# An attention layer with a quantised feed-forward layer: steps of the maxima in another order, TensorE's order finer, z and its rounding later, setup moved between engines

## The chip, the cores and the metric
One core of a Trainium2 chip. The metric is device time in microseconds. The kernel before took 703.73 us, the median of 3 runs (701.5 to 705.04).

## The reference
For 16 batches of x (512 x 128, fp32), with C = 128, 16 heads of width 8, one k and one v shared by all heads:

```python
n = layernorm(x)
q, (k, v) = (n @ Wc_down) @ Wq_up, (n @ Wc_down) @ Wkv_up
att = softmax(causal(q k^T / sqrt(8)))            # 16 heads x 512 x 512
x = x + (att @ v) @ Wc_proj
n = layernorm(x)
x_int = clip(round(n / scale), -127, 127)
x = x + (x_int * scale) @ (ternary_weight - 1).T + bias
```

## The kernel before, in words
The work is a pipeline over batches. A turn `it` works at four batches at once: stage Q (layer norm, q and k in three bf16 parts) for batch it, stage M (row maxima of the scores) for it-1, stage B (scores, exponentials, causal masks, products with v) for it-2 and, from slot 10 on, for it-1, and stage C (projection, second layer norm, rounding, feed-forward, store) for it-3. Turns run from -1 to 18; turns 3 to 11 are a loop of three passes over three turns, the others are written out. SyncE, TensorE, ScalarE, VectorE and GpSimd each have a `turn` function with a fixed order by hand, and wait on each other by semaphores. Each engine does its own list strictly in order.

A turn has 12 slots (`SLOTS`), a slot 4 places for maxima. In a slot TensorE does the scores of one unit (4 or 2 chunks of 512 columns, `scores`, L355), the products of the unit two slots back (`products`, L382), four places' steps of the maxima (`maxima`, L404) and at most one set of small matmuls on the bank `aux_ps` (transposes, projections). Unit u is the pair (head group u // 3, kind u % 3): kind 0 has the first key block, kind 1 the second and fourth, kind 2 the third. At slot s < 10 the scores are those of unit s+2 of batch it-2.

Three score banks: a chunk's matmul waits until the exponential three chunks back is done (L365). Three banks of maxima: step k waits until VectorE has reduced step k-3 (L408). One bank `pv_ps`: the first product of units 0 and 6 waits until ScalarE has copied the bank (L386, L533). The products of a unit wait for GpSimd's masks (L384, L798), which wait for all exponentials of that unit (L800).

A step of the maxima is the tile pair (2g, 2g+1) for g < 8, or one tile i from 16 to 31; a tile is one matmul of 32*(i//2+1) columns. A half turn has 24 steps, first the 8 pairs by rising width, then the 16 single tiles by rising width. `step_places` (L52) lays them on the 24 places of a half by the middle of their cost, columns plus 130, so that a place may hold none, one, two or three.

Beside that, in a full turn: ScalarE copies pv_ps at the start of slots 0 and 6, scales z at slot 6 (L549, after the exponentials; it needs the second layer norm), and xn at slots 7 and 8 (L556, two tiles each; it needs the first layer norm). GpSimd does masks in each slot first, then k2 and kf in slot 2, q2 and q3 in slot 3, the small arithmetic of the next batch's layer norm in slot 4 (`small_ln1`), that of the second layer norm in slot 5 (`normalise2`), rounds z in slot 7 (`round_z`, L817) and adds the bias in slot 8 (L862). VectorE, at (slot, place), reduces the steps of the place and then does what stands at it: the clip z_lo at (8,2), which waits for `z_rounded`, z_hi at (9,0), xq at (9,2). TensorE transposes xq in slot 10.

Setup: GpSimd makes the identities, small constants, one_hot and above (L747 to L758), and after the first layer norm the constant rows of the three k_rows (L760). SyncE moves one_hot and above into all three buffers at turn 0, waits for them, and then moves keys and queries.

## Time and profile before

| | before |
|---|---|
| median of 3 runs | 703.73 us |
| profiled execution, its own time | 703.06 us |
| its span, first to last instruction | 701.4 us |
| mean granted TensorE clock | 0.966 |
| busy: TensorE, VectorE, GpSimd, ScalarE | 598.4, 494.5, 468.8, 456.8 us |
| first matmul of the maxima | 39.45 us |
| one turn | 38.27 us |

A busy time is the sum over an engine's instructions. A timeline row gives the start and the length of a group of like instructions, and in brackets how long the engine had been idle and which instruction of which engine released it. A matmul's length is modelled, so the distance between starts says more than the length. A window row gives length, busy time by engine, and the granted clock (1.00 is 2.4 GHz, 0.50 is 1.2 GHz).

### The profile page before, as it was taken

Reading aid. Unit: us, or ns where it says so; the run is one execution under the profiler, and the core shown is the slowest. Engines: PE = TensorE matmul, PEld = TensorE weight load, DVE = VectorE, ACT = ScalarE, POOL = GpSimd, SP = SyncE. Lnnn points to the kernel's source line nnn. Section 1 sums busy time; section 2 is a strip of 40 time slices with the busy share of each in tenths; the row PEclk is TensorE's granted clock in tenths of the full one; section 3 lists DMA queues with packets and bytes.
Section 4 is the critical chain, followed back from the end, with each engine's and each line's share of the span. In section 5 each row is a group of like instructions: output and inputs, shape, how many; then the busy total and the mean of one; then the engine's idle time right before and its main releaser. Section 6 shows DMA issues by size and latency. Waiting matters only on the chain.

```text
span 701.4 us, 16077 instructions
## 1 busy us (share of the span) xinstructions
PE 598.4 (85%) x4808; PEld 325.0 (46%) x4808; DVE 494.5 (71%) x1245; ACT 456.8 (65%) x894; POOL 468.8 (67%) x657
## 2 busy tenths in 40 slices
PE   1468989898988989899898989898989989998851
PEld 1224445555554545555454545455555545554321
DVE  3166867787876778787787877787878888878222
ACT  2203767776767677776668677777768687666741
POOL 8421756768687576768586776768686876757642
PEclk9995999999998999999999999999999999999995
DMA  6323040404022040404122130404032221310100
GB/s 158 87 66 94 11 118 5 126 19 125 20 81 67 14 115 19 127 18 124 25 61 69 36 109 22 124 17 125 21 89 56 59 68 28 88 33 2 33 16 15
DMA packets 82377, 43.70 MB, mean 62 GB/s; under 512 B 29136, under 2 KB 82192, under 8 KB 82192
## 3 DMA queue, kind: packets, MB, share of 16 engines
q1 hardware_dynamic: 81216, 42.34, 23.0%
q8 instruction: 45, 0.74, 0.4%
q10 hardware_dynamic: 1072, 0.27, 0.2%
q14 instruction: 44, 0.36, 0.2%
HBM read 8.66 MB, written 4.19 MB: 18 GB/s over the span
## 4 chain that ended last, share of the span: by engine, by line
PE 40%; POOL 16%; ACT 16%; issue 11%; SPq 9%; DMA 3%; DVE 3%; ACTq 0%; POOLq 0%; DVEq 0%
PE pv_ps L392 13%; ACT probs L528 10%; PE max_ps L417 10%; POOL probs L805 7%; PE score_ps L370 5%; SPq L282 4%; DMA q_rows<-m_parts 3%; POOL ln L774 3%; ACT z L554 3%; SPq L310 2%; PE score_ps L373 2%; ACT y_raw L533 2%; PE aux_ps L463 2%; PE aux_ps L452 2%; PE score_ps L377 2%
## 5 line engine op out<-in xcount | busy, mean ns | idle before, releaser
L615 DVE TENSOR_REDUCE neg_max<-max_ps 128x1 f32<-128x352 f32 (+15 forms) x768 | 376.0, 525 | 145.4 <-PE max_ps L417 143.9
L528 ACT ACTIVATE probs<-score_ps 128x512 f32<-128x512 f32 x640 | 344.7, 604 | 88.7 <-PE score_ps L370 69.2
L805 POOL TENSOR_SCALAR_AFFINE_SELECT probs<-probs 128x512 f32<-128x512 f32 x256 | 280.3, 1107 | 158.6 <-ACT probs L528 158.3
L417 PE MATMUL max_ps<-k_max,q_rows 104*128 104x32 bf16 (+15 forms) x1024 | 243.6, 304 | 17.6 <-DVE neg_max L615 10.1
L392 PE MATMUL pv_ps<-probs,v_ones 128*32 128x512 f32 (+3 forms) x2048 | 179.8, 446 | 14.3 <-ACT y_raw L533 10.6
L417 PEld LDWEIGHTS max_ps<-k_max,q_rows 104*128 104x128 bf16 x1024 | 122.6, 148 | 137.4 <-DVE neg_max L615 80.1
L370 PE MATMUL score_ps<-q_rows,k_rows 107*128 107x512 bf16 x256 | 88.8, 389 | 24.5 <-ACT probs L528 19.9
L392 PEld LDWEIGHTS pv_ps<-probs,v_ones 128*32 128x32 f32 x2048 | 47.5, 109 | 80.1 <-issue 60.0
L373 PE MATMUL score_ps<-q_rows,k_rows 107*128 107x384 bf16 x256 | 78.3, 333 | 0.3 <-ACT probs L528 0.3
L554 ACT ACTIVATE z<-x,ln 128x128 f32<-128x128 f32 x64 | 26.4, 483 | 56.4 <-POOL ln L813 56.4
L374 PE MATMUL score_ps<-q_rows,k_rows 107*128 107x128 bf16 x256 | 56.3, 220 | 0.0
L377 PE MATMUL score_ps<-q_rows,k_rows 107*128 107x256 bf16 x256 | 42.1, 276 | 7.2 <-issue 5.7
L370 PEld LDWEIGHTS score_ps<-q_rows,k_rows 107*128 107x128 bf16 x256 | 25.1, 101 | 40.4 <-ACT probs L528 28.0
L562 ACT ACTIVATE xn<-xa,ln 128x128 f32<-128x128 f32 x64 | 28.0, 500 | 16.1 <-POOL ln L780 16.1
L373 PEld LDWEIGHTS score_ps<-q_rows,k_rows 107*128 107x128 bf16 x256 | 26.6, 104 | 24.5 <-ACT probs L528 14.6
L533 ACT COPY y_raw<-pv_ps 128x512 f32<-128x512 f32 x32 | 33.6, 1052 | 5.4 <-issue 4.4
L774 POOL TENSOR_TENSOR ln<-ln,half_neg 128x4 f32<-128x4 f32 x32 | 32.5, 1017 | 2.7
L377 PEld LDWEIGHTS score_ps<-q_rows,k_rows 107*128 107x128 bf16 x256 | 21.7, 99 | 25.6 <-ACT probs L528 10.8
L374 PEld LDWEIGHTS score_ps<-q_rows,k_rows 107*128 107x128 bf16 x256 | 25.5, 99 | 10.3 <-issue 0.5
L863 POOL TENSOR_TENSOR x1b<-x,bias_sb 128x512 f32<-128x512 f32 x16 | 25.3, 1583 | 0.0
L837 POOL TENSOR_SCALAR k<-k_r,part_col 72x512 bf16<-72x512 f32 x16 | 11.1, 691 | 17.2 <-DVE k_r L667 17.2
L459 PE MATMUL aux_ps<-ident,xn 128*128 128x128 f32 x64 | 11.1, 301 | 13.1 <-ACT xn L562 13.1
(86 smaller groups left out, 542.3 us busy)
## 6 DMA issues: line engine op xcount, KB each, us to landing
q_rows<-q SPq DMA_DIRECT2D x144, 128.0 KB
xa<-in_L_attn_x_dram SPq DMA_DIRECT2D x16, 256.0 KB, 4.9
xr<-in_L_attn_x_dram SPq DMA_DIRECT2D x16, 256.0 KB, 5.0
out_dram<-o_sb SPq DMA_DIRECT2D x16, 256.0 KB, 2.3
k_max<-kf SPq DMA_DIRECT2D x16, 144.0 KB
k_max<-kf SPq DMA_DIRECT2D x16, 108.0 KB
q_rows<-one_hot SPq DMA_DIRECT2D x3, 512.0 KB, 6.7
q_rows<-m_parts SPq DMA_DIRECT2D x96, 8.0 KB, 2.4
```

The source lines that it names most:

```text
L370: s = pe.matmul(bank, kr[0:K_S, 0:128], q_rows[ring][0:K_S, 4 * hq + n, :], start=True, stop=True)
L373: pe.matmul(bank[:, :, 0:24], kr[0:K_S, 128:256], queries(n, 1), start=True, stop=True)
L374: s = pe.matmul(bank[:, :, 24:32], kr[0:K_S, 384:512], queries(n, 3), start=True, stop=True)
L377: s = pe.matmul(bank[:, 256 * e:256 * e + 256], kr[0:K_S, 256:384], queries(2 * n + e, 2), start=True, stop=True)
L392: s = pe.matmul(places(pv_ps[32 * r:32 * r + 32, :])[:, :, 8 * j:NTILE], v[:, j, hq % 2, :], heads[:, r, :, at:at + NTILE - 8 * j], start= ...
L417: s = pe.matmul(max_ps[:, k % 3, n * width:n * width + width], half[:, i:8 * T:NTILE], k_max[ring][0:K_MAX, n64, PAIR * second:PAIR * seco ...
L528: act.activation(probs[kind][:, 512 * n:512 * n + 512], score_ps[:, (ring + chunk) % 3], ACT.Exp, scale=SCALE).then_inc(exp_done, 1)
L533: act.copy(by_place(y_raw[:, pair, :]), places(pv_ps[:, :])).then_inc(pv_copied, 1)
L554: act.activation(z[:, n, :], x1[:, n, :], ACT.Identity, bias=ln2[:, 3, n:n + 1], scale=ln2[:, 4, n:n + 1]).then_inc(z_done, 1)
L615: dve.tensor_reduce(neg_max[:, p, tiles[0]:tiles[0] + n], src, AX_X, ALU.max, negate=True).then_inc(max_done, 1)
L774: pool.tensor_tensor(ln[:, 2, :], ln[:, 0, :], half_neg[:, :], ALU.pow).then_inc(step, 1)
L805: pool.affine_select(out=v, in_=v, compare_op=ALU.is_ge, fill=0.0, base=0, pattern=[[0, 4], [1, TQ], [TQ, 8]], channel_multiplier=-1).then ...
```

## The change
- The steps of the maxima are three by three: a single tile from the wide end, a pair from the narrow end, the next single tile. Each of the 48 places has one step.
- TensorE's parts of a slot are generators. It takes a score chunk, a tile, a score chunk, a tile, the products, then tile, score, tile, one small matmul, score, small matmul, tile, small matmul, tile, small matmul, and what is left. A chunk of kind 2 comes in two halves with other work between.
- ScalarE's z moves from slot 6 to slot 7, two scalings after two exponentials, twice. Two of xn move from slot 7 to slot 5.
- GpSimd's round_z moves from slot 7 to slot 8, behind the masks of slot 8, and the bias from 8 to 7. VectorE's z_lo, z_hi and xq move to (8,3), (9,1), (9,3).
- Setup: one_hot, above, the rows of k_rows and v_ones are VectorE's; GpSimd makes only a 32x32 triangle. SyncE moves the first buffer's constants at its start, the others after the first queries.

```diff
 
-STEPS = [(p, g, tiles) for p in range(2)
-         for g, tiles in [(g, (2 * g, 2 * g + 1)) for g in range(8)] + [(i // 2, (i,)) for i in range(16, NTILE)]]
+
+STEPS = [(p, tiles[0] // 2, tiles) for p in range(2) for n in range(NTILE // 4)
+         for tiles in ((NTILE - 1 - 2 * n,), (2 * n, 2 * n + 1), (NTILE - 2 - 2 * n,))]
 NSTEP = len(STEPS)
-def step_places():
...
+assert NSTEP == 4 * SLOTS
+PLACES = [[k] for k in range(NSTEP)]
...
+            def move_constants(n):
+                sp.dma_start(q_rows[n][R_MASK:R_MASK + PAIR],
+                             one_hot[:, :].rearrange("p (h t) -> p h t", h=1).broadcast_to([PAIR, H, T])).then_inc(hot_moved, 16)
+                sp.dma_start(k_max[n][R_MASK:R_MASK + PAIR], above[:, :, :]).then_inc(hot_moved, 16)
...
+                    if isinstance(it, int) and it < RING:
+
+                        sp.wait_ge(rows_set, 3 * (it + 1))
+                    move_keys(sp, it, ring)
...
+                if isinstance(it, int) and it == 0:
+                    for n in range(1, RING):
+                        move_constants(n)
...
             sp.dma_start(xa[:, 0], tokens(x[0])).then_inc(x_loaded, 16)
+            sp.wait_ge(const_set, N_CONST)
+            move_constants(0)
...
+                        pe.matmul(bank[:, 0:256], kr[0:K_S, 256:384], queries(2 * n, 2), start=True, stop=True)
+                        yield
+                        pe.matmul(bank[:, 256:512], kr[0:K_S, 256:384], queries(2 * n + 1, 2),
+                                  start=True, stop=True).then_inc(score_ready, 1)
...
+            def turn_input(it):
+                wait(pe, xn_done, (it + 2) * NT)
+                aux_wait(it, "Qtr")
+                for n in range(NT):
+                    s = pe.transpose(aux_ps[:, 128 * n:128 * n + 128], xn[:, n, :], ident[:, :])
+                    if n == NT - 1:
+                        s.then_inc(aux_filled, 1)
+                    yield
+
+            def make_queries(it):
+                aux_wait(it, "Qq")
+                pe.matmul(aux_ps[:, :], wdq[:, :], xnT[:, :], start=True, stop=True).then_inc(aux_filled, 1)
+                yield
...
+            def maxima(b, ring, slot):
+
+                for k in range(4 * slot, 4 * slot + 4):
...
-                    s.then_inc(max_ready, 1)
+                        if n == len(tiles) - 1:
+                            s.then_inc(max_ready, 1)
+                        yield
...
+                    steps, tiles, extra = iter(()), iter(()), iter(())
...
-                    next(steps, None)
-                    next(steps, None)
                     if m:
-                        maxima(it - 1, rm, 4 * slot)
-                    if b:
-                        products(it - 2, rb, slot)
-                    if m:
-                        maxima(it - 1, rm, 4 * slot + 1)
-                    next(steps, None)
-                    if m:
-                        maxima(it - 1, rm, 4 * slot + 2)
-                    next(steps, None)
+                        tiles = maxima(it - 1, rm, slot)
                     if slot == 0 and c:
-                        turn_products(it, it - 3, 1, "Yb")
+                        extra = turn_products(it, it - 3, 1, "Yb")
+                    if slot == 1 and q:
...
+                    if slot == 2 and q:
+                        extra = make_queries(it)
...
+                        extra = turn_input(it)
...
+                    if slot == 0 and isinstance(it, int) and 1 <= it <= RING:
+                        pe.wait_ge(hot_moved, 16 * N_HOT * (1 if it == 1 else RING))
+                        pe.wait_ge(rows_set, 3 * it)
+                    next(steps, None)
+                    next(tiles, None)
+                    next(steps, None)
+                    next(tiles, None)
+                    if b:
+                        products(it - 2, rb, slot)
+                    next(tiles, None)
+                    next(steps, None)
+                    next(tiles, None)
+                    next(extra, None)
+                    next(steps, None)
+                    next(extra, None)
+                    next(tiles, None)
+                    next(extra, None)
+                    next(tiles, None)
+                    next(extra, None)
+                    for _ in itertools.chain(steps, tiles, extra):
+                        pass
+
+                    if slot == 9 and isinstance(it, int) and it == 0:
...
+            def scale_input(it):
+
+
+                wait(act, z_rounded, it - 3)
+                wait(act, ln2_step, (it - 2) * 5)
+                for n in range(NT):
+                    act.activation(z[:, n, :], x1[:, n, :], ACT.Identity,
+                                   bias=ln2[:, 3, n:n + 1], scale=ln2[:, 4, n:n + 1]).then_inc(z_done, 1)
+                    yield
+                    steps, extra = iter(()), iter(())
                     if slot < B_FROM and b:
-                        exps(it - 2, (ring - 2) % RING, UNITS - B_FROM + slot)
+                        steps = exps(it - 2, (ring - 2) % RING, UNITS - B_FROM + slot)
                     if slot >= B_FROM and m:
-                        exps(it - 1, (ring - 1) % RING, slot - B_FROM)
+                        steps = exps(it - 1, (ring - 1) % RING, slot - B_FROM)
+                    if slot == 7 and c:
+                        extra = scale_input(it)
+                    for some in (steps, extra, steps, extra):
+                        next(some, None)
+                        next(some, None)
...
-                    if slot == 6 and c:
-
-                        wait(act, z_rounded, it - 3)
-                        wait(act, ln2_step, (it - 2) * 5)
-                        for n in range(NT):
-                            act.activation(z[:, n, :], x1[:, n, :], ACT.Identity,
-                                           bias=ln2[:, 3, n:n + 1], scale=ln2[:, 4, n:n + 1]).then_inc(z_done, 1)
-                    if slot in (7, 8) and on(it, has_next):
+                    if slot in (5, 8) and on(it, has_next):
 
                         if not isinstance(it, int) or it >= 0:
                             wait(act, aux_filled, aux_use(it - 1, "Qtr") + 1)
                         wait(act, ln1_step, (it + 2) * 4)
-                        for n in ((0, 1), (2, 3))[slot - 7]:
+                        for n in (0, 1) if slot == 5 else (2, 3):
                             act.activation(xn[:, n, :], xa[:, (ring + 1) % RING, n, :], ACT.Identity,
                                            bias=ln1[:, 3, n:n + 1], scale=ln1[:, 2, n:n + 1]).then_inc(xn_done, 1)
...
+            dve.memset(above[:, :, :], 0.0).then_inc(const_set, 1)
+            dve.wait_ge(const_set, 1)
+            dve.wait_ge(pool_set, POOL_SET)
...
+            def set_up_rows():
+                for n in range(RING):
+
+                    dve.memset(k_rows[n][64:96, :], 0.0).then_inc(rows_set, 1)
+                    dve.memset(k_rows[n][96:128, :], 1.0).then_inc(rows_set, 1)
+                    dve.wait_ge(rows_set, 3 * n + 2)
+                    dve.memset(k_rows[n][96:R_M, :], 0.0).then_inc(rows_set, 1)
...
+                    if isinstance(it, int) and it == FIRST_TURN and at == (3, 1):
+                        set_up_rows()
...
-                    if at == (8, 2) and c:
+                    if at == (8, 3) and c:
                         wait(dve, z_rounded, it - 2)
...
-                    if at == (9, 0) and c:
+                    if at == (9, 1) and c:
...
-                    if at == (9, 2) and c:
+                    if at == (9, 3) and c:
...
+            done(pool.memset(tri[:, :], 0.0))
+            keep(tri[:, :], ALU.is_ge, NEG, 0, [[-1, PAIR]], 1)
+            assert count[0] == POOL_SET
...
-                        set_up_rows()
...
                     if slot == 7 and c:
+                        pool.tensor_tensor(x1b[:, :, :], x1[:, :, :],
+                                           bias_sb[:, :].rearrange("p (a c) -> p a c", a=1).broadcast_to([128, NT, C]),
+                                           ALU.add).then_inc(x1b_done, 1)
+                    if slot == 8 and c:
 
                         if not isinstance(it, int) or it > 3:
                             wait(pool, aux_free, aux_use(it - 1, "Cffn") + 1)
                         round_z(it - 3)
-                    if slot == 8 and c:
-                        pool.tensor_tensor(x1b[:, :, :], x1[:, :, :],
-                                           bias_sb[:, :].rearrange("p (a c) -> p a c", a=1).broadcast_to([128, NT, C]),
-                                           ALU.add).then_inc(x1b_done, 1)
```

## Rows read from the trace of the kernel before

**Rows 1.** The page: span, and busy time (share of the span) with instructions of TensorE.
```profile
span 701.4 us, 16077 instructions
...
PE 598.4 (85%) x4808; PEld 325.0 (46%) x4808; DVE 494.5 (71%) x1245; ACT 456.8 (65%) x894; POOL 468.8 (67%) x657
```

**Rows 2.** View by windows, one undisturbed turn.
```profile
core 0: us, PE busy (x) PEld busy (x) DVE busy (x) ACT busy (x) POOL busy (x), PEclk, DMA share, GB/s
499.00:537.30 38.30, 35.66 (x303) 19.89 (x301) 31.07 (x78) 28.30 (x57) 28.34 (x39) 1.00 0.25 66
```

**Rows 3.** Timeline of TensorE: start, us, line, operation, names, shape, xcount [idle before, releaser].
```profile
467.33 0.33 PE L373 MATMUL score_ps<-q_rows,k_rows 107*128 107x384 bf16 x1
...
478.93 0.39 PE L417 MATMUL max_ps<-k_max,q_rows 104*128 104x512 bf16 x1
479.16 0.60 PE L377 MATMUL score_ps<-q_rows,k_rows 107*128 107x256 bf16 x4
...
480.38 0.31 PE L417 MATMUL max_ps<-k_max,q_rows 104*128 104x64 bf16 x2 [0.54 <-DVE neg_max L615]
480.82 1.06 PE L392 MATMUL pv_ps<-probs,v_ones 128*32 128x512 f32 x8
...
487.10 0.39 PE L370 MATMUL score_ps<-q_rows,k_rows 107*128 107x512 bf16 x1 [1.19 <-ACT probs L528]
487.32 0.60 PE L401 MATMUL aux_ps<-ident,y_raw 128*128 128x128 f32 x4
...
505.60 0.33 PE L373 MATMUL score_ps<-q_rows,k_rows 107*128 107x384 bf16 x1
```

**Rows 4.** Timeline of GpSimd in the same turn.
```profile
470.52 2.12 POOL L805 TENSOR_SCALAR_AFFINE_SELECT probs<-probs 128x512 f32<-128x512 f32 x2 [2.18 <-ACT probs L528]
...
480.24 0.20 POOL L780 TENSOR_TENSOR ln<-ln 128x4 f32<-128x4 f32 x1
...
489.62 0.63 POOL L820 TENSOR_SCALAR z_up<-z 128x512 f32<-128x512 f32 x1
491.28 2.31 POOL L805 TENSOR_SCALAR_AFFINE_SELECT probs<-probs 128x512 f32<-128x512 f32 x2 [1.03 <-ACT probs L528]
```

**Rows 5.** Timeline of ScalarE in the same turn.
```profile
479.66 1.02 ACT L533 COPY y_raw<-pv_ps 128x512 f32<-128x512 f32 x1
...
484.91 1.65 ACT L554 ACTIVATE z<-x,ln 128x128 f32<-128x128 f32 x4 [3.33 <-POOL ln L813]
...
488.38 0.87 ACT L562 ACTIVATE xn<-xa,ln 128x128 f32<-128x128 f32 x2
489.15 2.06 ACT L528 ACTIVATE probs<-score_ps 128x512 f32<-128x512 f32 x4
```

**Rows 6.** View of waits, whole span: engine, line, waited for: us, times, longest.
```profile
ACT z L554 <- POOL ln L813: 56.4, 16, 6.6
```

**Rows 7.** Timeline of VectorE in that turn, then its groups by form.
```profile
490.59 0.42 DVE L691 TENSOR_SCALAR z_lo<-z_up 128x512 f32<-128x512 f32 x1
...
L615 DVE TENSOR_REDUCE neg_max<-max_ps 128x1 f32<-128x384 f32 x64 | 34.9, 547 | 2.1 <-PE max_ps L417 1.8
...
L696 DVE SCALAR_TENSOR_TENSOR xq<-z_lo,z_hi 128x512 bf16<-128x512 f32 x16 | 16.2, 1013 | 0.1
```

**Rows 8.** End of the kernel: TensorE's timeline after its longest wait, and that window.
```profile
670.33 0.39 PE L370 MATMUL score_ps<-q_rows,k_rows 107*128 107x512 bf16 x1 [2.80 <-ACT probs L528]
...
670.70:674.10 3.40, 3.40 (x22) 1.61 (x20) 1.38 (x4) 2.31 (x6) 1.68 (x2) 0.50 0.00 0
```

**Rows 9.** Timeline of the setup, all engines.
```profile
0.94 0.82 DVE L588 MEMSET v_ones<- 128x256 f32 x3 [0.94 <-PEq L880]
...
6.21 3.71 POOL L753 MEMSET above<- 32x4352 bf16 x1
...
6.73 3.28 DVE L679 TENSOR_SCALAR wt_b<-wt_i 128x128 bf16<-128x128 int32 x1
...
13.36 0.19 POOL L771 TENSOR_SCALAR ln<-mv 128x4 f32<-128x4 f32 x1
...
39.45 2.63 PE L417 MATMUL max_ps<-k_max,q_rows 104*128 104x32 bf16 x16 [6.71 <-DMA q_rows<-q]
```

More of the change, by code:

```diff
@@ new lines, in make_keys, with make_values @@
+            def make_keys(it):
+                aux_wait(it, "Qk")
+                pe.matmul(aux_ps[0:KV, :], wdkv[:, :], xnT[:, :], start=True, stop=True).then_inc(aux_filled, 1)
+                yield
+            def make_queries(it):
+                aux_wait(it, "Qq")
+                pe.matmul(aux_ps[:, :], wdq[:, :], xnT[:, :], start=True, stop=True).then_inc(aux_filled, 1)
+                yield
+            def make_values(it):
+                aux_wait(it, "Qv")
+                for n in range(NT):
+                    s = pe.matmul(aux_ps[:, 16 * n:16 * n + 16], k_r[64:KV, 128 * n:128 * n + 128],
+                                  ident[64:KV, 64:KV], start=True, stop=True)
+                    if n == NT - 1:
+                        s.then_inc(aux_filled, 1)
+                    yield
@@ new lines, in turn_rounded, with feed_forward @@
+            def turn_rounded(it):
+                wait(pe, xq_done, it - 2)
+                aux_wait(it, "Ctr")
+                for n in range(NT):
+                    s = pe.transpose(aux_ps[:, 64 * n:64 * n + 64].bitcast(BF16), xq[:, n, :], ident_b[:, :])
+                    if n == NT - 1:
+                        s.then_inc(aux_filled, 1)
+                    yield
+            def feed_forward(it):
+                aux_wait(it, "Cffn")
+                for n in range(NT):
+                    s = pe.matmul(aux_ps[:, 128 * n:128 * n + 128], xqT[:, 128 * n:128 * n + 128], wt_T[:, :],
+                                  start=True, stop=True)
+                    if n == NT - 1:
+                        s.then_inc(aux_filled, 1)
+                    yield
@@ L479, in turn @@
-                    if slot == 11 and c:
-                        aux_wait(it, "Cffn")
-                        for n in range(NT):
-                            s = pe.matmul(aux_ps[:, 128 * n:128 * n + 128], xqT[:, 128 * n:128 * n + 128], wt_T[:, :],
-                                          start=True, stop=True)
-                        s.then_inc(aux_filled, 1)
-                    if slot == 6 and q:
-                        aux_wait(it, "Qv")
-                        for n in range(NT):
-                            s = pe.matmul(aux_ps[:, 16 * n:16 * n + 16], k_r[64:KV, 128 * n:128 * n + 128],
-                                          ident[64:KV, 64:KV], start=True, stop=True)
-                        s.then_inc(aux_filled, 1)
+                        extra = project(it)
```

167 lines of the change are left out of this document (67 added, 100 removed).

## The prediction

> **What bounds the kernel now.** I read first the page's busy times [rows 1]: TensorE is busy 598.4 of 701.4 us, no other engine over 71%. The profiled execution took 703.06 us, 1.7 us more than its span and 0.7 us under the median of 703.73 us, so the sum below is made on 703.06 and needs no correction. Then one undisturbed turn in the view by windows [rows 2]: in 38.3 us TensorE is busy 35.66 us, VectorE 31.07, ScalarE 28.30, GpSimd 28.33. Three full engines take turns on short queues, so a busy share doesn't say what ends a turn; the order of events does, and I follow it in the timeline of one turn. The first score of slot 2 starts at 467.33, the same one a turn later at 505.60 [rows 3]: the period is 38.27 us. I count from 467.33, call it T, and take four places.
>
> At T+3.2 (470.52) GpSimd starts the masks of slot 2, and from there it has no gap: masks, k2/kf, masks, q2/q3, masks, and the small layer norm of the next batch, whose last product ends at 480.24+0.20 = 480.44, that is 9.92 us later [rows 4]. GpSimd is then about a slot behind the others. The products of slot 6 start at T+13.5 (480.82), after ScalarE's copy of pv_ps at 479.66 [rows 3, 5]. The second layer norm ends just before 484.91; ScalarE stood 3.33 us for it, then did the four scalings z (1.65 us) in one piece, and TensorE, which is only three score banks ahead, waited 1.19 us for the next exponential until 487.10 [rows 3 to 5]. Over the span that is ScalarE's wait for the layer norm, 56.4 us in 16 times [rows 6]. The last exponential of slot 8 ends at 489.15+2.06 = 491.21. GpSimd had rounded z before it (489.62 to 490.25), and VectorE clips it at 490.59 without a wait [rows 4, 5, 7].
>
> **The change, part by part, for a turn.**
>
> Steps of the maxima. 64 matmuls and 48 reductions stay; each third step is now a narrow pair between two wide singles, widths per three steps 1024-64n plus 64(n+1), so every three have 1088 columns. VectorE's reductions cost what they cost before (a 384-wide one 0.55 us [rows 7]); only their order changes. It takes away the burst of small steps at the middle of a turn, where TensorE stood 0.54 us [rows 3]. But that wait lies just ahead of the wait for the copy of pv_ps, in slot 6, and is swallowed by it. I put the gain at 0; its bounds are 0 and 0.7 us.
>
> TensorE's order. Nothing is added in work. Small matmuls between large ones gain only where a weight load stands bare. I bound it by 0 and 0.5 us a turn (the four transposes of a set, 0.60 us as modelled [rows 3], would have to become nearly free to give more) and value it at 0.3. But the fourth score now comes after the extra matmuls. In slot 2 that is Qq, two passes over 512 columns, about as long as the eight of the products (1.06 us as modelled [rows 3]), less a tile that formerly stood ahead of that score, so the last exponential of slot 2, and with it GpSimd's chain, starts about 0.5 us later; in slot 1 the same holds for k1, on which Qq's bank waits (0.3 us more). Bounds 0 and 1.2 us; I take 0.8.
>
> xn from slots 7 and 8 to 5 and 8. The two scalings of slot 5 (0.87 us [rows 5]) need the small layer norm of that turn, which GpSimd ends 9.92 us after it began slot 2, at T+3.2+0.8+9.9 = T+13.9. ScalarE is a queue: behind them stands the copy of pv_ps (1.02 us), behind this the exponentials of slot 6, and for the copy waits the first product of slot 6. So it starts at 13.9+0.87+0.95+0.15 = T+15.9 instead of T+13.5: +2.4 us. TensorE arrives there at about T+12 and stands 3.9 us. If the layer norm came in time this would be +0.9 at most.
>
> z from slot 6 to slot 7, two scalings, two exponentials, two scalings. The wait of 1.19 us on TensorE and a later small one (0.25 us) go. From the products of slot 6 to the last exponential of slot 8 were 491.21-480.82 = 10.4 us. Now: TensorE 2.5 us to finish slot 6, 0.5 to the first exponential of slot 7, and ScalarE 2.05+1.65+2.05 us [rows 5] for the exponentials of two slots with z between: 8.8 us. That is -1.6 us.
>
> Rounding from GpSimd's slot 7 to slot 8, behind the masks of slot 8. This is the step that decides. The masks of slot 8 wait for all four exponentials of slot 8. Then two masks 2.12 to 2.31 us and the rounding 0.63 us [rows 4]: z_up is there 2.9 us after the last exponential. VectorE asks for it after the last reduction of slot 8 (place 8,3; one place later than before), and all later reductions stand behind it in its queue. TensorE has three banks of maxima, so it may run on to the step (9,3), which waits for the reduction of (9,0). Released: 2.9, clip 0.42, reduction of (9,0) 0.55, handshake 0.1 = 4.0 us after the exponential. Left to itself TensorE would reach that step 1.5 us after it: its last score of slot 8 precedes that exponential's end by 0.25+0.59+0.2, and between lie a tile and all but 0.4 us of slot 9 (2.5 us). It stands 2.5 us. Nothing hides it, since scores, products and tiles are one queue.
>
> The clips. VectorE has z_hi (estimated at 0.8 us, between the 0.42 of z_lo and the 1.01 of xq) and xq (1.01 us [rows 7]) to do beside four more reductions of about 0.5 us each while it catches up: xq is ready 3.9 us after z_lo ended, and the transposes of xq in slot 10 wait for it some 1.0 us. A slot of TensorE is the sum of its parts, from start to start in the timeline: products 1.0, 1.0 or 0.6 us (kinds 0, 1, 2; 480.82 is a set of kind 0), four score chunks 0.87 or two 0.44 (the four half chunks at 479.16), the maxima 0.60 to 0.76 (512 columns 0.23, from 478.93 to 479.16), and the extra matmuls 0.22 to 0.86, with 0.2 us for going to the products and back [rows 3]. That makes slot 10 2.8, slot 11 2.4, slot 0 2.7, slot 1 3.4, slot 6 3.1, slot 9 2.5 us. From the release of (9,3) to the next slot 2: 0.4 + slot 10 2.8+1.0 + slot 11 2.4 + slot 0 2.7 and its wait for the copy of pv_ps (0.95 estimated; the like wait in slot 6 is 0.54 and 0.3 now) + slot 1 3.4 = 13.7 us. With the 4.0: 17.7 us, where now 505.60-491.21 = 14.4 us lie. That is +3.3 us.
>
> Turn: +2.4 -1.6 +3.3 = +4.1, less 0.3 for the interleaving = +3.8 us; 42.1 instead of 38.27 us.
>
> The clock. After a wait of 2.80 us at the end of the kernel TensorE's granted clock was 0.50 for 3.4 us: TensorE, started again at 670.33, was at the lower of its two levels, 1.2 instead of 2.4 GHz [rows 8]. The new wait of 3.9 us is longer. At half the clock 3.4 us of work cost 1.7 us more, and here that work (slot 6) leads to the exponentials. Bounds: never, 0; each turn, 1.7 us and 1.0 more after the second wait. Most waits between 1.2 and 1.5 us didn't bring it down, so I take one turn in two: +0.8 us.
>
> Setup. VectorE builds the tables now, and GpSimd doesn't make them ahead of the first layer norm, which GpSimd came to at 13.36, straight from its tables [rows 9]. A fill of 32x4352 took GpSimd 3.71 us; by three fills of 256 columns in 0.82 us it would be 4.6 on VectorE. With four copies (1.2 us, like rows of that width) and the statistics (1.3 us) the layer norm starts at 0.9+3.7+1.2+1.3 = 7.2 to 8.1 us. From there to the first maxima at 39.45 the chain is the same: -5.2 us, bounds -2 and -6.5. Only one third of the constants is moved ahead of the keys; the other four transfers fall between turns, under SyncE's idle time. The rows k_rows and v_ones on VectorE (about 6 us) end before it is asked for k_r.
> The Trainium skill (SBUF — State Buffer, "Two separate sides") says that VectorE in some modes and GpSimd lock one port pair, the loser blocked for the whole instruction. The trace agrees: the conversion of the ternary weights on VectorE, 128 columns, took 3.28 us while GpSimd's fill ran [rows 9]. By that rule the fill on VectorE could hold GpSimd's small constants up, and the setup would give 3 us less.
>
> **Sum.** 12 turns have all stages (it 3 to 14): 12x(3.8+0.8) = 55. Turns 15 and 16 have no xn but the rounding: 2x2.5 = 5. Turn 2 has xn alone: 1.5. Setup -5.2. Turn 17 has no maxima: 0. 703.06+56 = 759; I say 760.
>
> **The rivals.**
> A, forecast, both waits open, 760 us (own range 735 to 788): 0.67.
> B, only the rounding wait decides, because the layer norm comes in time for slot 5 (GpSimd less behind). Turn +2.1: 12x2.1+5-5 = +25, 728 us. For it: ScalarE now ends slot 5 only 0.7 us ahead of the layer norm. Against: GpSimd has no gap in that stretch. 0.13.
> C, the clock falls in every turn: 12x(3.8+2.7)+5+1.5-5 = +80, 783 us, up to 795. 0.07.
> D, faster: the rounding's lateness is absorbed, since TensorE isn't what a turn ends on there. Then what remains is the gain: 1.19+0.25 us of z, 0.54 us and the half microsecond beside it around the middle, 2.5 us in 14 turns = 35, and 5 of setup: 663 us. It decides if the step (9,3) is reached later than 4.0 us after slot 8's last exponential. Against: it is reached after 1.5. For it: VectorE is idle 7 us a turn. 0.11.
> E, only the setup moves anything (both effects even out): 698 to 703 us. 0.02.
>
> From no change a measurement tells about 0.5%, 3.5 us. Faster: D and most of E, 0.12. Same: 0.02. Slower: A, B, C, 0.86. The range 724 to 792 holds A and C almost whole and most of B, and leaves out D.
>
> **What would show it.** VectorE's clip z_lo waits about 2.5 to 4 us for z_up in every full turn, and the maxima's matmul of place (9,3) about 2.5 us for VectorE. ScalarE's xn waits for the layer norm, TensorE's first product of slot 6 for the copy 3 us or more. ScalarE's z no longer waits for the layer norm. Granted clock 0.50 in stretches of the loop. First maxima at about 34 us. A period near 42.5 us. The forecast is wrong if the period is under 38.3 us, and its central step if z_lo finds z_up ready.

## The result, and the profile after

The changed kernel takes 826.35 us (median of 4 runs, 825.13 to 828.23), where the kernel before took 702.62 us on the same chip: ratio 1.176, 95% interval 1.172 to 1.180. It is 124 us slower. I had forecast slower, but 57 us of it: 760 us, with a range up to 792 us that doesn't hold the measured time.

The page of the kernel after, which answers to [rows 1], with the slices of the granted clock (40 equal slices of the span, in tenths of full speed):

```profile
span 823.4 us, 16064 instructions
...
PE 667.9 (81%) x4808; PEld 355.5 (43%) x4808; DVE 507.7 (62%) x1259; ACT 466.9 (57%) x894; POOL 447.3 (54%) x638
...
PEclk9959797989979798698888979898898979989895
```

TensorE has the same 4808 matmuls and is busy 69.5 us longer. So of the 122 us by which the span is longer, more than half is the same work done slower, and the rest is mostly waiting. The row of the clock dips all along. The waits (view of waits, whole span; engine, line, waited for: us in total, times, longest):

```profile
PE max_ps L486 <- DVE neg_max L699: 55.7, 47, 3.2
DVE z_lo L777 <- POOL z_up L889: 52.0, 16, 6.3
...
PE pv_ps L392 <- ACT y_raw L597: 47.4, 30, 4.1
...
ACT xn L625 <- POOL ln L849: 25.9, 15, 7.2
...
ACT z L591 <- POOL ln L882: 7.4, 3, 6.6
```

z no longer waits for the layer norm (7.4 us in 3 times, [rows 6] had 56.4 in 16). In its place VectorE's clip waits for the rounding, TensorE's maxima for VectorE, and xn for the small layer norm, as the prediction named them.

One turn on TensorE (timeline: start, us, instruction, [idle before, releaser]), to be laid beside [rows 3]. The first score of slot 2 starts at 505.18 and 552.90, a period of 47.7 us instead of 38.27:

```profile
487.24 0.27 PE L427 MATMUL aux_ps<-ident,xn 128*128 128x128 f32 x1
490.62 0.36 PE L486 MATMUL max_ps<-k_max,q_rows 104*128 104x352 bf16 x1 [3.11 <-DVE neg_max L699]
...
505.18 0.22 PE L372 MATMUL score_ps<-q_rows,k_rows 107*128 107x128 bf16 x1
...
518.65 0.23 PE L486 MATMUL max_ps<-k_max,q_rows 104*128 104x32 bf16 x1 [0.43 <-DVE neg_max L699]
521.15 1.06 PE L392 MATMUL pv_ps<-probs,v_ones 128*32 128x512 f32 x8 [2.27 <-ACT y_raw L597]
...
526.63 1.94 PE L392 MATMUL pv_ps<-probs,v_ones 128*32 128x384 f32 x16
...
552.90 0.22 PE L372 MATMUL score_ps<-q_rows,k_rows 107*128 107x128 bf16 x1
```

TensorE stands 3.11 us ahead of the tile of place (9,3) and 2.27 us ahead of the products of slot 6 (it had stood 0.43 us for a reduction just before). The line at 526.63 is the one that I had not reckoned with: sixteen products in 1.94 us, while the same sixteen take 1.07 us elsewhere. The view by windows shows why (PE busy, PEld, DVE, ACT, POOL with their instructions, then the granted clock):

```profile
491.97:495.38 3.41, 3.41 (x25) 1.55 (x18) 2.30 (x5) 1.60 (x4) 0.00 (x0) 0.50 0.00 0
495.40:522.60 27.20, 23.34 (x192) 12.79 (x190) 19.64 (x53) 18.45 (x34) 18.80 (x26) 1.00 0.17 43
522.70:529.50 6.80, 6.80 (x34) 3.59 (x34) 2.27 (x6) 2.44 (x5) 2.80 (x8) 0.50 0.69 180
529.50:536.00 6.50, 5.62 (x48) 3.23 (x46) 3.92 (x9) 5.76 (x12) 4.66 (x5) 1.00 0.12 24
```

Behind each of the two waits TensorE runs at a granted clock of 0.50, the lower of its two levels (1.2 instead of 2.4 GHz): 3.4 us in slots 9 and 10, 6.8 us in slots 6 and 7. In both stretches it is busy without a gap, so all that work is on the path. It is so from turn 3 to turn 14, 9.6 to 15.1 us at 0.50 from one slot 6 to the next; in the earlier turns most of it is one stretch of 10.2 us from slot 6 on. In the kernel before the turn shown was at 1.00 throughout [rows 2], and only two of its full turns have a low stretch, of 6.8 and 3.4 us.

The other engines in that turn, answering to [rows 4, 5, 7]; first GpSimd's timeline, then ScalarE's, then VectorE's:

```profile
488.15 0.62 POOL L889 TENSOR_SCALAR z_up<-z 128x512 f32<-128x512 f32 x1
488.73 1.09 POOL L874 TENSOR_SCALAR_AFFINE_SELECT probs<-probs 128x512 f32<-128x512 f32 x1
...
509.36 2.12 POOL L874 TENSOR_SCALAR_AFFINE_SELECT probs<-probs 128x512 f32<-128x512 f32 x2 [2.24 <-ACT probs L581]
...
519.08 0.20 POOL L849 TENSOR_TENSOR ln<-ln 128x4 f32<-128x4 f32 x1
```

```profile
483.80 2.09 ACT L581 ACTIVATE probs<-score_ps 128x512 f32<-128x512 f32 x4
...
519.31 0.88 ACT L625 ACTIVATE xn<-xa,ln 128x128 f32<-128x128 f32 x2 [1.00 <-POOL ln L849]
520.10 1.00 ACT L597 COPY y_raw<-pv_ps 128x512 f32<-128x512 f32 x1
...
531.41 2.09 ACT L581 ACTIVATE probs<-score_ps 128x512 f32<-128x512 f32 x4
```

```profile
488.81 1.29 DVE L777 TENSOR_SCALAR z_lo<-z_up 128x512 f32<-128x512 f32 x1 [2.91 <-POOL z_up L889]
```

The layer norm ends at T+14.1 (519.28 with T = 505.18), behind it xn, then the copy, then the products at T+15.97. The last exponential of slot 8 ends at 485.89, two masks and the rounding follow, and z_lo starts at 488.81. It takes 1.29 us where it took 0.42 [rows 7]: a mask of GpSimd runs beside it, from 488.73 to 489.82. The Trainium skill (SBUF — State Buffer, "Two separate sides") says that VectorE, in some of its modes, and GpSimd share one port pair, and that whichever comes second is blocked until the other's instruction is over. This row agrees.

### The profile page after: what moved, and what is told of

The parts are those of the page before. It is cut to its first block, busy times and chain, and to the rows that moved or that the text cites. A ratio compares the mean times of both kernels' runs of the same rounds, so it can differ in the third digit from the quotient of the medians.

```text
span 823.4 us, 16064 instructions
## 1 busy us (share of the span) xinstructions
PE 667.9 (81%) x4808; PEld 355.5 (43%) x4808; DVE 507.7 (62%) x1259; ACT 466.9 (57%) x894; POOL 447.3 (54%) x638
## 4 chain that ended last, share of the span: by engine, by line
PE 46%; POOL 17%; issue 13%; ACT 13%; DVE 6%; SPq 2%; DMA 1%; ACTq 1%; POOLq 0%; DVEq 0%
PE pv_ps L392 15%; PE max_ps L486 11%; POOL probs L874 9%; PE score_ps L368 7%; ACT probs L581 5%; PE aux_ps L445 4%; ACT y_raw L597 3%; DVE neg_max L699 3%; POOL ln L843 2%; PE aux_ps L434 2%; PE aux_ps L401 1%; PE score_ps L373 1%; POOL z_up L889 1%; DVE z_lo L777 1%; ACT xn L625 1%
## 5 line engine op out<-in xcount | busy, mean ns | idle before, releaser
L699 DVE TENSOR_REDUCE neg_max<-max_ps 128x1 f32<-128x512 f32 (+15 forms) x768 | 383.5, 527 | 205.8 <-PE max_ps L486 198.3
L486 PE MATMUL max_ps<-k_max,q_rows 104*128 104x512 bf16 (+15 forms) x1024 | 310.7, 319 | 64.0 <-DVE neg_max L699 55.7
L392 PE MATMUL pv_ps<-probs,v_ones 128*32 128x512 f32 (+3 forms) x2048 | 202.2, 495 | 49.7 <-ACT y_raw L597 47.4
L486 PEld LDWEIGHTS max_ps<-k_max,q_rows 104*128 104x128 bf16 x1024 | 144.8, 145 | 219.1 <-issue 103.5
L368 PE MATMUL score_ps<-q_rows,k_rows 107*128 107x512 bf16 x256 | 106.3, 442 | 0.0
L777 DVE TENSOR_SCALAR z_lo<-z_up 128x512 f32<-128x512 f32 x16 | 19.8, 1239 | 52.0 <-POOL z_up L889 52.0
L376 PE MATMUL score_ps<-q_rows,k_rows 107*128 107x256 bf16 x128 | 36.2, 283 | 5.4 <-issue 5.3
L445 PEld LDWEIGHTS aux_ps<-ident,k_r 16*128 16x128 f32 x128 | 29.5, 303 | 18.9 <-issue 15.8
L378 PE MATMUL score_ps<-q_rows,k_rows 107*128 107x256 bf16 x128 | 36.8, 287 | 0.0
L445 PE MATMUL aux_ps<-ident,k_r 16*128 16x16 f32 x128 | 34.3, 369 | 1.4 <-DVE q_r L755 1.4
L368 PEld LDWEIGHTS score_ps<-q_rows,k_rows 107*128 107x128 bf16 x256 | 28.4, 111 | 15.5 <-issue 8.1
L372 PEld LDWEIGHTS score_ps<-q_rows,k_rows 107*128 107x128 bf16 x256 | 27.1, 106 | 9.7 <-ACT probs L581 3.7
```

The lines of the kernel that those rows point to most:

```text
L368: pe.matmul(bank, kr[0:K_S, 0:128], q_rows[ring][0:K_S, 4 * hq + n, :], start=True, stop=True).then_inc(score_ready, 1)
L372: pe.matmul(bank[:, :, 24:32], kr[0:K_S, 384:512], queries(n, 3), start=True, stop=True)
L378: pe.matmul(bank[:, 256:512], kr[0:K_S, 256:384], queries(2 * n + 1, 2), start=True, stop=True).then_inc(score_ready, 1)
L392: s = pe.matmul(places(pv_ps[32 * r:32 * r + 32, :])[:, :, 8 * j:NTILE], v[:, j, hq % 2, :], heads[:, r, :, at:at + NTILE - 8 * j], start= ...
L445: s = pe.matmul(aux_ps[:, 16 * n:16 * n + 16], k_r[64:KV, 128 * n:128 * n + 128], ident[64:KV, 64:KV], start=True, stop=True)
L486: s = pe.matmul(max_ps[:, k % 3, n * width:n * width + width], half[:, i:8 * T:NTILE], k_max[ring][0:K_MAX, n64, PAIR * second:PAIR * seco ...
```

## Experiments

What stood to be told apart: do the two waits make the 124 us, by their length or by the clock behind them; what does the rest of the change (steps, finer order, z, setup) cost or bring. Ratios are to runs of the kernel before on the same chip; spans and periods are from the profiles.

**The clock, in the kernel after.** Work that nobody needs, put where TensorE comes to stand. In both runs one transpose of xn in slot 9 is repeated 24 times, in turns 2 to 14. In slot 6, just ahead of the wait, a_fill repeats a 32-column tile 30 times and a_fillw a 512-column tile ten times, in turns 3 to 15:

```diff
-                    s = pe.transpose(aux_ps[...], xn[:, n, :], ident[:, :])
+                    for _ in range(24 if n == 1 and full(it) else 1):
+                        s = pe.transpose(aux_ps[...], xn[:, n, :], ident[:, :])
...
-                        s = pe.matmul(max_ps[...], ...)
+                        for _ in range(30 if k == HALF + 1 and n == 0 and full(b) else 1):   # a_fillw: 10 if k == HALF
+                            s = pe.matmul(max_ps[...], ...)
```

> The changed kernel with useless work added: in turns 2 to 14 one 32-column tile ahead of slot 6's products is done 30 times and one transpose of slot 9, ahead of the late tile, 24 times (each writes the same values again). Both lie in TensorE's two long waits. Theory CLOCK: of the 9.5 us by which a turn grew, about 5 come from stretches at granted clock 0.50 (10.2 us of 47.7 in a turn) that the two waits of 2.25 and 3.11 us bring on. Kept busy, TensorE keeps its clock: the stretches of 0.50 inside the loop go, a turn is 42.5 to 44 us, the whole 755 to 780 us, with some 690 more matmuls. Rival ORDER: the finer order of TensorE itself is slow (bare weight loads, more changes between kinds of matmuls) and the low clock costs nothing, since the other engines set the pace then: the time stays at 826 us or rises by up to 10.

Measured 820.8 us, 1.169 (1.163 to 1.176): almost nothing came back. In the turn shown TensorE stands only 0.45 and then 0.61 us in slot 6, but the thirty 32-column matmuls didn't keep the clock there. In most turns the low time is as long as before the filling, 10.2 us, now in one stretch from slot 6 on; a period at 0.89 (window of a_fill):

```profile
440.00:488.00 48.00, 45.33 (x360) 26.50 (x359) 31.57 (x79) 29.33 (x57) 27.80 (x39) 0.89 0.20 54
```

> As a_fill, but the useless work of slot 6 is wide: the 512-column tile ahead of the products is done 10 times (2.2 us) instead of a 32-column tile 30 times; slot 9's 24 transposes stay. a_fill lost the stretch at 0.50 after slot 9 but kept one of 10.2 us from slot 6 on. If it is how much the array does and not whether instructions follow each other, wide work keeps the clock and the stretches at 0.50 go from the loop: a turn of 42.5 to 44.5 us, the whole 755 to 785 us. If the low clock of slot 6 has another cause (the small matmuls on k_r, or ORDER), it stays at 815 to 825 us.

Measured 780.0 us, 1.107 (1.100 to 1.115): 46 us faster than the kernel after, by more work. The window of a_fillw over more than a turn, at full clock, and from its timeline the tile of (9,3) and the products of slot 6:

```profile
440.00:490.00 50.00, 46.97 (x380) 28.85 (x378) 36.25 (x94) 33.27 (x64) 34.31 (x49) 1.00 0.24 62
...
461.70 0.37 PE L491 MATMUL max_ps<-k_max,q_rows 104*128 104x352 bf16 x1 [0.59 <-DVE neg_max L704]
...
490.66 1.07 PE L395 MATMUL pv_ps<-probs,v_ones 128*32 128x512 f32 x8 [0.97 <-ACT y_raw L602]
```

The period falls from 47.7 to 43.1 us in turns like this one. TensorE still stands 0.59 and 0.97 us for the same releasers, so the added work ended ahead of both and delayed neither. So 4.6 us of such a turn are the clock's, where I had put 0.8. Over the whole it is 46 us, as some turns of a_fillw keep a low stretch.

**Each wait taken out of the kernel after.** Rounding back in slot 7 (the bias add in 8), xn back in 7 and 8, and both:

```diff
                     if slot == 7 and c:
-                        pool.tensor_tensor(x1b[:, :, :], ...)
-                    if slot == 8 and c:
                         ...
                         round_z(it - 3)
+                    if slot == 8 and c:
+                        pool.tensor_tensor(x1b[:, :, :], ...)
...
-                    if slot in (5, 8) and on(it, has_next):
+                    if slot in (7, 8) and on(it, has_next):
```

> The changed kernel with the rounding of z back in GpSimd's slot 7 and the bias in slot 8; VectorE's places as changed. Theory CLOCK and WAITS: z_lo finds z_up ready, the wait of 3.11 us at place (9,3) and its stretch of 0.50 (3.4 us) go, and with them 3.1+0.4+0.9 (z_lo blocked beside a mask) +1.0 (xq) +1.7 (clock) us of a turn, less what slot 6 then waits longer: a turn of 41 to 43 us, the whole 730 to 760 us. Rival ORDER: only the wait itself goes and something else takes its place, over 790 us.

775.5 us, 1.104 (1.100 to 1.109): less came back than forecast. The wait at (9,3) is gone; that of slot 6 stays, and the low clock is no shorter for it, 10.2 us in a turn of 44.4 (window of a_round7):

```profile
470.00:514.40 44.40, 40.35 (x300) 21.67 (x300) 31.19 (x79) 28.97 (x57) 28.50 (x40) 0.88 0.22 58
```

> The changed kernel with the first two scalings xn back in ScalarE's slot 7. WAITS: the copy of pv_ps no longer stands behind the layer norm, slot 6's products start 2 to 3 us earlier in a turn and the 6.8 us at 0.50 after them go or shrink; the rounding's wait of 3 us stays. A turn of 43 to 45 us, the whole 765 to 795 us. ORDER: under 15 us gained.

770.5 us, 1.098 (1.091 to 1.105), mean granted clock 0.943 instead of 0.880. The wait at (9,3) stays:

```profile
497.43 0.52 PE L486 MATMUL max_ps<-k_max,q_rows 104*128 104x352 bf16 x1 [3.17 <-DVE neg_max L699]
```

> The changed kernel with both undone: rounding in slot 7, xn in slots 7 and 8; what is left are the mixed steps, TensorE's finer order, z in slot 7 between exponentials, and the new setup. WAITS and CLOCK: no wait over 2 us in a turn, no stretch of 0.50 in the loop outside the points where it had them before, a turn of 37.5 to 38.8 us, the whole 690 to 710 us, 5 us of it from the setup. ORDER: a turn of 40 us or more, the whole over 725 us.

719.8 us, 1.023 (1.016 to 1.029), period 39.7 us: between the two forecasts. The two moves cost 51 and 56 us and, together, 106.6: they add up. 17 us stay unexplained by them.

**The same two moves made alone in the kernel before.**

```diff
-                    if slot in (7, 8) and on(it, has_next):
+                    if slot in (5, 8) and on(it, has_next):          # b_xn5
...
-                    if at == (8, 2) and c:                           # b_round8: rounding in slot 8,
+                    if at == (8, 3) and c:                           # the three clips one place later
```

> The kernel before with one part of the change: rounding in GpSimd's slot 8 behind the masks, bias in slot 7, the clips one place later. WAITS: VectorE's z_lo waits 2 to 4 us for z_up in each turn, TensorE then 1.5 to 2.5 us for a bank of maxima: a turn 40 to 41.5 us, the whole 735 to 760 us. If the late rounding only hurt beside the new order of steps, under 715 us.

747.8 us, 1.062 (1.059 to 1.066): as the wait theory had it. A turn of 40.8 us with TensorE at full clock and busy as before (35.74 us, [rows 2] 35.66); only the wait is new. z_lo takes 1.29 us here too, so its longer time is part of these 2.5 us. In seven of the twelve full turns a stretch of 3.4 us at 0.50 comes on top. The turn at full clock:

```profile
482.95 0.39 PE L417 MATMUL max_ps<-k_max,q_rows 104*128 104x416 bf16 x1 [2.25 <-DVE neg_max L615]
...
441.00:482.00 41.00, 35.74 (x300) 19.77 (x300) 30.71 (x78) 28.33 (x56) 28.00 (x40) 1.00 0.23 63
```

> The kernel before with one part: two of xn in ScalarE's slot 5. The copy of pv_ps in slot 6 then comes 1.6 us later, behind the layer norm, but z still waits for the second layer norm in that slot, and the wait before slot 7's scores covers most of it: WAITS says 700 to 715 us. If this move costs by itself what it costs in the changed kernel (826 less 770), over 740 us.

743.3 us, 1.056 (1.052 to 1.060). Here the theory of the waits missed by far. TensorE stands only 1.77 us, but behind it the clock is low for 6.8 us, in nearly every turn (timeline, then windows, of b_xn5):

```profile
514.90 0.31 PE L417 MATMUL max_ps<-k_max,q_rows 104*128 104x64 bf16 x2 [0.55 <-DVE neg_max L615]
516.98 1.20 PE L392 MATMUL pv_ps<-probs,v_ones 128*32 128x512 f32 x8 [1.77 <-ACT y_raw L533]
518.11 0.86 PE L417 MATMUL max_ps<-k_max,q_rows 104*128 104x96 bf16 x6
518.90 1.89 PE L488 MATMUL aux_ps<-ident,k_r 16*128 16x16 f32 x8
...
443.00:484.00 41.00, 38.14 (x301) 21.06 (x300) 29.91 (x78) 28.74 (x55) 28.48 (x39) 0.92 0.23 62
476.81:483.64 6.83, 6.83 (x39) 4.11 (x40) 2.46 (x7) 2.85 (x7) 3.27 (x8) 0.50 0.70 204
```

TensorE is busy 38.14 us in 41.0 us instead of 35.66 in 38.3: 2.5 of the 2.7 us by which the stretch is longer (the full period is 41.3 us). Whether the wait or the clock is the price is what the next three runs tell.

Alone in the kernel before the two moves cost 44 and 39 us, 83 together; in the changed kernel they cost 106.6. So 23 us of the 124 come only where they meet the rest of the change. Part of it is clock: with the late xn alone (a_round7) a turn of the changed kernel has 10.2 us at 0.50, and b_xn5 has 6.8. Which part of the rest brings this on wasn't tested.

**The clock alone.** b_xn5 with four or eight needless 512-column tiles ahead of the products of slot 6, and the kernel before with four as a control:

```diff
+                    if k == HALF + 1 and full(b):
+                        for _ in range(8):        # 4 in b_xn5_w4 and in b_w4
+                            pe.matmul(max_ps[:, k % 3, 0:512], half[:, 0:8 * T:NTILE],
+                                      k_max[ring][0:K_MAX, 7, PAIR:PAIR + 512], start=True, stop=True)
```

> The kernel before with xn in slots 5 and 8, and in slot 6 of turns 2 to 14 four more 512-column tiles, whose output is written over (0.9 us of work, none of it needed), put behind the wait of 0.5 us and ahead of the products that wait 1.8 us for the copy of pv_ps. CLOCK (my theory for the 40 us that xn's place costs alone: the wait itself moves the turn little, the 6.8 us at a granted clock of 0.50 behind it cost the rest): the wait shrinks to about 0.9 us, the granted clock stays at 1.00 behind it in most turns, and the kernel takes 704 to 722 us. WAIT (rival: the 1.8 us of standing, carried on through ScalarE's queue, are the price): the added work hides in the wait, nothing else changes, 738 to 748 us.

722.5 us, 1.024 (1.017 to 1.032): more than half of it back, 17.2 us above the kernel before instead of 39.3, and just above the range of CLOCK.

> The same with eight such tiles (1.8 us), which fill the whole wait. CLOCK: no low stretch is left, 704 to 725 us, a few us of it because the tiles reach past the wait. WAIT: 740 to 755 us.

708.75 us, 1.005 (1.002 to 1.008): 3.4 us above the kernel before instead of 39.3. The same order, the same late copy, 1.8 us more work in a turn, and the period is 38.3 us again, at full clock (timeline and windows of b_xn5_w8):

```profile
525.67 1.95 PE L420 MATMUL max_ps<-k_max,q_rows 104*128 104x512 bf16 x8 [0.54 <-DVE neg_max L622]
527.76 1.07 PE L392 MATMUL pv_ps<-probs,v_ones 128*32 128x512 f32 x8
529.30 1.06 PE L495 MATMUL aux_ps<-ident,k_r 16*128 16x16 f32 x8
...
354.60:678.70 324.10, 304.96 (x2554) 168.44 (x2553) 242.30 (x601) 237.60 (x457) 230.63 (x313) 1.00 0.21 56
```

The eight small matmuls on k_r take 1.06 us here and 1.89 us in b_xn5. The tiles stand in turns 3 to 15. Turns 1 and 2 have none, keep their low clock and are together 8.5 us longer than in the kernel before, as much as the whole profiled span is longer (709.9 us and 701.4). In the turns from 3 on, moving xn in the kernel before costs nothing but the clock.

> The kernel before itself with the four tiles in slot 6, the control: what the added work costs where no long wait hides it. There are 0.3 to 0.5 us of waiting at that place, so 0.4 to 0.6 us of the 0.9 show in a turn, if TensorE's time is what counts there: 708 to 712 us. If ScalarE's queue sets that stretch anyway: 702 to 706 us. If the low clock that the kernel before has in its loop comes from that wait, it goes, and the kernel is faster than before: 695 to 701 us.

703.3 us, 0.999 (0.996 to 1.002): the control shows no cost of the added work, and no gain.

**The rest of the change.** The mixed steps, one a place, alone in the kernel before:

```diff
-STEPS = [(p, g, tiles) for p in range(2)
-         for g, tiles in [(g, (2 * g, 2 * g + 1)) ...] + ...]
+STEPS = [(p, tiles[0] // 2, tiles) for p in range(2) for n in range(NTILE // 4)
+         for tiles in ((NTILE - 1 - 2 * n,), (2 * n, 2 * n + 1), (NTILE - 2 - 2 * n,))]
+PLACES = [[k] for k in range(NSTEP)]
```

> The kernel before with one part: the mixed order of steps, one a place; nothing else. The changed kernel without its two waits took 720 us with a setup 5 us shorter, so something else costs some 20 us. If it is the steps: 715 to 725 us here. If it is TensorE's finer order (bare loads beside small matmuls, fourth score late) or z in slot 7: 695 to 706 us here.

705.0 us, 1.001 (0.999 to 1.003): nothing, as forecast. The new setup alone in the kernel before (c_setup), and with it z in slot 7 and the clips one place later (c_z7):

> The kernel before with the new setup alone. The first maxima started at 39.45 us before and at 34.88 after: 4.6 us less, and nothing in the loop changes: 697.5 to 700.5 us. If the constants that SyncE moves after the first queries hold up turn 1, 702 us or more.

702.1 us, 0.998 (0.995 to 1.002). The first maxima start 5.6 us earlier (33.83 instead of 39.45, [rows 9]), but the whole gains at most 3.5 us by the interval, less than forecast.

> The kernel before with the new setup, ScalarE's z in slot 7 between exponentials and the clips at (8,3), (9,1), (9,3); steps, TensorE's order, xn and rounding as before. If the wait of 1.19 us and the 0.25 us after z were a real cost, 14 turns get up to 1.4 us shorter: 680 to 693 us. If the second layer norm (GpSimd) keeps z just as late in slot 7, the gain is what the setup gives: 695 to 701 us. If z in slot 7 is what costs the 20 us that are left in the changed kernel without its two waits, over 710 us.

701.1 us, 0.997 (0.994 to 1.000). By the medians z in slot 7 brings 1 us beside c_setup, which lies within both intervals, though it takes away a wait of 1.2 us in each turn. Other waits come in its place. TensorE's waits for exponentials (19.9 us in 14 times in the kernel before) are all but gone, but it waits for the maxima on their way into q_rows, which GpSimd prepares, 15.6 us in 12 times instead of 4.6 in 4, and for GpSimd's masks 9.2 us in 15 times instead of 2.7 in 4. One of them (timeline of c_z7):

```profile
499.07 0.59 PE L380 MATMUL score_ps<-q_rows,k_rows 107*128 107x512 bf16 x2 [1.65 <-DMA q_rows<-m_parts]
```

The 17 us left in a_both: z back in slot 6 (c_order), or TensorE's order made coarser at two places (c_fine: the fourth score ahead of the small matmuls, and the eight matmuls on k_r in one piece):

```diff
-                    yield
+                yield                    # c_fine: one piece for all of k_r
...
+                    next(steps, None)    # c_fine: the fourth score's place
                     next(extra, None)
-                    next(steps, None)
                     next(extra, None)
```

> The changed kernel with rounding in slot 7, xn in 7 and 8 and z in one piece back in slot 6: left are the mixed steps, TensorE's finer order and the setup. If the finer order is what costs the 20 us: 710 to 725 us. If z in slot 7 did: 695 to 702 us.

720.9 us, 1.024 (1.019 to 1.029), as a_both: z is not it.

> The changed kernel with rounding in slot 7 and xn in 7 and 8, the fourth score ahead of the small matmuls and the eight matmuls on k_r (16 columns each) together instead of pairwise between others. If the late fourth score (exponentials and masks 0.5 us later in slots 1 and 2) and the bare weight loads of those eight matmuls (0.13 and 0.19 us from start to start against 0.11 in one piece) make the 20 us: 700 to 710 us, against 720 us with them.

704.9 us, 1.001 (0.999 to 1.004): 15 of the 17 us back, period 38.27 us in a turn without a low stretch. In a_both the fourth score of that slot comes late, behind the k_r matmuls, which take longer in pieces (timeline of a_both, then of c_fine):

```profile
497.64 0.38 PE L486 MATMUL max_ps<-k_max,q_rows 104*128 104x512 bf16 x1
...
497.95 0.39 PE L445 MATMUL aux_ps<-ident,k_r 16*128 16x16 f32 x2
498.27 0.28 PE L378 MATMUL score_ps<-q_rows,k_rows 107*128 107x256 bf16 x1
498.49 0.39 PE L445 MATMUL aux_ps<-ident,k_r 16*128 16x16 f32 x2
...
499.16 0.61 PE L445 MATMUL aux_ps<-ident,k_r 16*128 16x16 f32 x4
499.71 0.39 PE L368 MATMUL score_ps<-q_rows,k_rows 107*128 107x512 bf16 x1
```

```profile
485.50 0.38 PE L486 MATMUL max_ps<-k_max,q_rows 104*128 104x512 bf16 x1
485.72 0.27 PE L378 MATMUL score_ps<-q_rows,k_rows 107*128 107x256 bf16 x1
485.92 1.06 PE L445 MATMUL aux_ps<-ident,k_r 16*128 16x16 f32 x8
...
487.18 0.38 PE L368 MATMUL score_ps<-q_rows,k_rows 107*128 107x512 bf16 x1
```

From the start of the 512-column tile to the fourth score of the slot it is 0.63 us in a_both and 0.22 us in c_fine. The two edits were made together, so how the 15 us split between them is open.

## Why the prediction was wrong, by its own steps

The turn grew from 38.3 to 47.7 us; the prediction had 42.9, of it 0.8 for the clock. a_fillw, where both waits stay open and the clock doesn't fall, tells the two apart: 43.1 us a turn, where the prediction without its clock term had 42.1, and 4.6 us for the clock instead of 0.8. Of the 4.8 us at full clock, 1.4 are the finer order (a_both, 39.7). The rounding has 2.3 to 2.5 (two turns of a_xn7 without a low stretch take 42.0; b_round8 40.8 beside 38.3). By subtraction about 1 us is left for the late xn.

**Where TensorE waits: right in the places, not in how long it stands.** Both places, both releasers and the rows that vanish are as written. Products of slot 6 at T+15.97 (15.9 forecast); last exponential of slot 8 to the tile of (9,3) 4.7 us (4.0; z_lo's 0.9 more than taken covers it); from there to the next T 14.56 us (13.7), and 12.99 at full clock (461.70 to 474.69 in a_fillw). But TensorE comes later to slot 6 than I had it and stands there 2.27 us, not 3.9, and 3.11 us at (9,3), not 2.5. So the premise of the clock step, that the new wait is longer than the 2.80 us of [rows 8], didn't hold for slot 6, and the clock fell behind it all the same. The rounding by itself costs 44 us (b_round8), 3.2 us for each of the 14 turns that have it, where the step said +3.3 (2.5 us in a turn at full clock; seven turns have a low stretch of 3.4 us as well). Rival D, by which this lateness is absorbed, is out.

**The clock: the step that failed.** I took it from one row, the wait of 2.80 us at the kernel's end with 3.4 us at 0.50 behind it [rows 8], argued that waits of 1.2 to 1.5 us didn't lower it, and so took one turn in two, one stretch, 0.8 us. The term measures 4.6 us. It failed in three ways: the clock falls in every turn, not in one of two; the stretch in slots 6 and 7 is 6.8 us and not 3.4; and a wait of 1.77 us is enough in that place (b_xn5). Between the products of slot 6 and the last exponential of slot 8 lie 12.35 us (521.15 to 533.50) where the prediction had 8.8; at full clock they are 9.41 (490.66 to 500.07 in a_fillw), so 2.9 of the 4.6 us are there. With 4.6 in place of 0.8 the sum would have been 12 x 3.8 = 46 us higher, 806 us. In whole times 760 us were 66 too few, and at least 36 of them are the clock (46 us by a_fillw, 10 in the sum). Rival C (in every turn) had the frequency, but priced it at 2.7 us from the same row.

**xn's +2.4 us: right in the row, wrong in what it costs.** The products are later by what I worked out, but the turn isn't by as much: with the clock kept up, xn in slot 5 leaves the kernel before at a period of 38.3 us (b_xn5_w8), as what follows has room for it there, and in the changed kernel about 1 us of the 2.4 is left.

**The finer order: wrong sign.** I valued it at -0.3 us; it costs 1.4 us a turn, 15 to 17 us in all (a_both, c_fine). The late fourth score I did price, but only by its effect on GpSimd in slot 2, not on every slot that has small matmuls.

**z: -1.6 us a turn forecast, 1 us in the whole kernel found** (c_z7 beside c_setup, within the intervals). The wait went, as written; that waits for GpSimd's maxima and masks would take its place was not in the prediction. **Steps: 0, right** (b_steps). **Setup: -5.2 us forecast.** VectorE's fill took 1.87 us where 4.6 was taken, and GpSimd's small constants beside it took as long as before. So the layer norm began at 5.82 and not at 7.2 to 8.1. The first maxima of the kernel after start at 34.88, 4.6 us earlier, but the whole gained 1.4 us (c_setup, 0 within its interval). Where the lead is lost isn't settled: one place that shows is a wait for the transfer of q_rows, 2.63 us at 97.39 in c_setup and 1.77 us at 101.62 before.

## What to carry to other kernels

A new wait on TensorE has two prices: its own length, less what the turn can absorb, and the work behind it at half the clock, which can be more than the wait. Take the second from the place itself and not from the wait's length: 1.77 us in slot 6 were followed by 6.8 us at 0.50 in nearly every turn (b_xn5), 2.25 us ahead of a tile of the maxima by 3.4 us in seven turns of twelve (b_round8). Filling the wait with wide, needless matmuls, short enough to end ahead of what releases it, is a cheap test that tells the two prices apart. Prices taken one at a time need not add up: the two moves cost 83 us alone and 106.6 beside the rest of the change. And small matmuls interleaved ahead of an instruction that another engine waits for were part of an order that cost 15 us.

## What the runs showed of the hardware

The length of a wait alone didn't tell what TensorE's granted clock did behind it. In b_xn5 it fell to 0.50 for 6.8 us after standing 0.55 and then 1.77 us around a few narrow tiles, with eight 16-column matmuls soon after; in b_round8 a wait of 2.25 us between wide tiles left the turn shown at 1.00, and the same wait was followed by 3.4 us at 0.50 in others. With thirty added 32-column matmuls in slot 6 the clock fell (a_fill, 0.89), with ten of 512 columns it didn't (a_fillw, 1.00), though TensorE stood about as long in both, 0.45 and 0.61 us and 0.97 us. The Trainium skill (TensorE: Matmul & The Clock Gate, "HAM oscillation — how this bites in real kernels") describes a loop whose wait comes back in every iteration and throws the engine to the lower clock each time. The trace agrees: 10.2 us at 0.50 in a turn of the kernel after, and none in most turns before. The waits in that page's loop are some 3 to 5 us; here 1.77 us were enough (b_xn5).

The same eight matmuls on k_r took 1.06 us in one piece. From the start of the first to the first score behind the last it was 1.26 us in c_fine, with a tile between, and 1.76 us in a_both, with a score and a tile among them. z_lo took 1.29 us beside a mask of GpSimd and 0.42 us without one.
